# A first chunk taken by tiles, and other banks and another order for the last chunk's projections

## What was changed

It acts at three places.

- Start: the first x chunk is loaded in two halves, with a semaphore each. TensorE runs 14 products of the unit matrix with itself, then transposes tile by tile as each normalised tile is done, and the first up step orders its products so that those that read xT_l come last.
- Chunk 0: the splits of the memories, wo, wq, wk, wv and the norms leave the up steps 4, 5 and 7 on VectorE and are done between the four down tiles (`late_weights`).
- Tail: queries, keys, values, transposes, norms and memory tiles of the last chunk use other banks; values come ahead of keys on TensorE and ScalarE and in the store queue; the transposes no longer wait for an addition; the credit of `mrow_in` is given at the start of the queue's program and not behind the loads of group 1.

```diff
--- before.py
+++ after.py
+WARM = 14
...
-        x0_in, x1_in, xr_in = sem("x0_in"), sem("x1_in"), sem("xr_in")
+        x0_in, x1_in, xr_in = [sem(f"x0_in{i}") for i in range(2)], sem("x1_in"), sem("xr_in")
...
@@ -448,6 +449,8 @@
                 dve.wait_ge(ln.ve_done, n)
                 apart(dve)
             for t in range(CT):
+                if first(n) and t % 2 == 0:
+                    dve.wait_ge(x0_in[t // 2], 16)
                 dve.bn_stats(ln.stats[:, t, :], X[:, chunk * CT + t, :]).then_inc(ln.st_done, 1)
             for t in range(CT):
                 dve.wait_ge(ln.st_done, n * CT + (t + 1))
@@ -482,6 +485,27 @@
                 for t in range(CT):
                     last = pe.transpose(at[k][:, t * P:(t + 1) * P], xn[:, t, k * P:(k + 1) * P], ident[:, :])
                 last.then_inc(ln.xTr_done, 1)
+
+        def pe_first_xT(pe):
+
+            for _ in range(WARM):
+                pe.matmul(bank[3][:, 0:P], ident[:, :], ident[:, :], start=True, stop=True)
+            for t in range(CT):
+                pe.wait_ge(ln_f.xn_done, t + 1)
+                for k in range(DK):
+                    last = pe.transpose(bank[k][:, t * P:(t + 1) * P], xn[:, t, k * P:(k + 1) * P], ident[:, :])
+                    if t == CT - 1:
+                        last.then_inc(ln_f.xTr_done, 1)
+
+        def pe_first_up(pe):
+
+            for w, dst, ready, free in ((wgs, half(0), ffn1.g_ready, ffn1.silu_done),
+                                        (wus, half(2), ffn1.u_ready, ffn1.mul_done)):
+                pe.wait_ge(free.sem, free.after(-2))
+                for n, (a, b, k) in enumerate(((0, 0, 0), (1, 0, 0), (0, 0, 1), (1, 0, 1), (0, 1, 0), (0, 1, 1))):
+                    pe.wait_ge(*((ln_f.xl_done, k + 1) if b else (ln_f.xh_done, k + 1)))
+                    last = pe.matmul(dst, w[a][:, k, 0:P], xT[b][:, k, :], start=n == 0, stop=n == 2 * 3 - 1)
+                last.then_inc(ready.sem, 1)
 
         def act_xT(act, ln, n, at):
             for k in range(DK):
@@ -659,30 +683,31 @@
         main_bank = [bank[i][:, :] for i in range(4)]
 
         def qk_bank(k, o):
-            return tail_bank[o] if k == LAST else main_bank[2 + o % 2]
+            at = (main_bank[2], tail_bank[2], tail_bank[2], tail_bank[3])
+            return at[o] if k == LAST else main_bank[2 + o % 2]
 
         def xT_bank(k):
-            return tail_bank[0:2] if k == LAST else main_bank[2:4]
+            return main_bank[0:2] if k == LAST else main_bank[2:4]
 
         def v_bank(k, t):
-            at = tail_bank[t // 2] if k == LAST else main_bank[t // 2]
+            at = (tail_bank[3], main_bank[2])[t // 2] if k == LAST else main_bank[t // 2]
             return at[:, (t % 2) * D:(t % 2 + 1) * D]
 
         def raw_bank(k):
-            return tail_bank[2] if k == LAST else main_bank[2]
+            return tail_bank[0] if k == LAST else main_bank[2]
 
         def turned_bank(k):
-            return tail_bank[3] if k == LAST else main_bank[0]
+            return tail_bank[1] if k == LAST else main_bank[0]
 
         def rel_bank(k):
-            return tail_bank[2] if k == LAST else main_bank[1]
+            return tail_bank[0] if k == LAST else main_bank[1]
 
         def mem_bank(b, t):
             if (b, t) < (B - 2, CT):
                 return main_bank[2:4] if t % CT == 1 else main_bank[0:2]
             if b == B - 2:
-                return tail_bank[0:2] if t == CT else tail_bank[2:4]
-            return tail_bank[2 * (t % 2):2 * (t % 2) + 2]
+                return tail_bank[2:4] if t == CT + 1 else tail_bank[0:2]
+            return tail_bank[2 - 2 * (t % 2):4 - 2 * (t % 2)]
 
         def down_bank(t):
             return main_bank[3 - t % 2][:, 0:D]
@@ -710,7 +735,9 @@
         def _(sp):
             x_v = x.rearrange("(n p) d -> p n d", p=P)
             out_v = out.rearrange("(n p) d -> p n d", p=P)
-            sp.dma_start(X[:, 0:CT, :], x_v[:, 0:CT, :]).then_inc(x0_in, 16)
+            for i in range(2):
+                tiles = slice(i * CT // 2, (i + 1) * CT // 2)
+                sp.dma_start(X[:, tiles, :], x_v[:, tiles, :]).then_inc(x0_in[i], 16)
             for i in range(UP):
                 cols = slice(i * UW, (i + 1) * UW)
                 sp.dma_start(wg_raw[:, :, cols], wg[:, :, cols]).then_inc(up_in["wg"][i], 16)
@@ -729,7 +756,7 @@
                 sp.dma_start(X[:, c * CT:(c + 1) * CT, :], x_v[:, c * CT:(c + 1) * CT, :]).then_inc(xr_in, 16)
 
 
-            for t in part_out + va_out:
+            for t in part_out + va_out + mrow_in:
                 t.give(sp)
 
             def project_chunk(k):
@@ -760,10 +787,10 @@
                 else:
                     parts(0)
                     parts(1)
+                if k == LAST:
+                    values(range(CT))
                 parts(2)
                 parts(3)
-                if k == LAST:
-                    values(range(CT))
 
             def ones_rows(g):
 
@@ -805,8 +832,6 @@
             ones_rows(1)
 
 
-            mrow_in[0].give(sp)
-            mrow_in[1].give(sp)
             for t in O_out:
                 t.give(sp)
 
@@ -1135,8 +1160,8 @@
                     memory_softmax(k // 2)
             act_xT(act, ln_p, LAST, xT_bank(LAST))
             queries(LAST)
+            values(LAST, range(CT))
             keys(LAST)
-            values(LAST, range(CT))
             norms_T(LAST)
             memory_softmax(B - 1)
 
@@ -1206,19 +1231,23 @@
                         dve.wait_ge(wd_hi, i + 1)
                         dve.tensor_tensor(wds[1][:, rows, :], wd_raw[:, rows, :], wds[0][:, rows, :].bitcast(F32),
                                           ALU.subtract).then_inc(wd_lo, 1)
-                if j == 4:
-                    dve.wait_ge(sp_hi, 1)
+
+            def late_weights(t):
+
+                if t < 2:
+                    m = slice(t * MEM // 2, (t + 1) * MEM // 2)
+                    dve.wait_ge(sp_hi, 2)
+                    dve.tensor_tensor(memTs[1][:, m, :, :], memT_raw[:, m, :, :], memTs[0][:, m, :, :].bitcast(F32),
+                                      ALU.subtract).then_inc(sp_lo, 1)
+                if t == 1:
                     dve.tensor_tensor(wos[1][:, :, :], wqkvo_raw[:, 3, :, :], wos[0][:, :, :].bitcast(F32),
                                       ALU.subtract).then_inc(sp_lo, 1)
-                if j == 5:
-                    dve.wait_ge(sp_hi, 2)
-                    dve.tensor_tensor(memTs[1][:, :, :, :], memT_raw[:, :, :, :], memTs[0][:, :, :, :].bitcast(F32),
+                for i in ((), (), (0, 1), (2,))[t]:
+                    w = (wqs, wks, wvs)[i]
+                    dve.wait_ge(sp_hi, 3 + i)
+                    dve.tensor_tensor(w[1][:, :, :], wqkvo_raw[:, i, :, :], w[0][:, :, :].bitcast(F32),
                                       ALU.subtract).then_inc(sp_lo, 1)
-                if j == 7:
-                    for i, w in enumerate((wqs, wks, wvs)):
-                        dve.wait_ge(sp_hi, 3 + i)
-                        dve.tensor_tensor(w[1][:, :, :], wqkvo_raw[:, i, :, :], w[0][:, :, :].bitcast(F32),
-                                          ALU.subtract).then_inc(sp_lo, 1)
+                if t == 3:
                     dve.wait_ge(sp_hi, 6)
                     dve.tensor_tensor(nrm[1][:, :, :], nrm_raw[:, :, :], nrm[0][:, :, :].bitcast(F32),
                                       ALU.subtract).then_inc(sp_lo, 1)
@@ -1340,7 +1369,6 @@
                         last.then_inc(am_step, 1)
                         dve.wait_ge(am_step, (b * BT + t) * 2 + (m // 2 + 1))
 
-            dve.wait_ge(x0_in, 16)
             dve_stats(dve, ln_f, 0, 0)
             dve_norm(dve, ln_f, 0, 0)
             up_part(0)
@@ -1381,6 +1409,8 @@
                     if k >= 0 and k % 2 and t == 1:
                         raw_sums(k)
                     residual_stats(c, t)
+                    if c == 0:
+                        late_weights(t)
                     if k >= 0 and t == 1:
                         raw_clip(k)
                     if k >= 0 and k % 2 and t == 2:
@@ -1455,9 +1485,10 @@
             queries(LAST)
             start(START[:EARLY])
             memory_add(B - 2, CT + 3)
+            start(START[EARLY:2 * EARLY])
             low(LAST, 2)
             low(LAST, 3)
-            start(START[EARLY:3 * EARLY])
+            start(START[2 * EARLY:3 * EARLY])
             raw_sums(LAST)
             raw_clip(LAST)
             relevance(B - 1)
...
@@ -1511,15 +1542,16 @@
 
             def values(k):
                 for t in range(CT):
-                    if k == LAST and t % 2 == 0:
-                        pe.wait_ge(rest_done.sem, rest_done.after(k * 4 + t // 2))
-                        pe.wait_ge(sf_done.sem, sf_done.after(k * DK + t // 2))
+                    if k == LAST and t == 2:
+                        pe.wait_ge(rest_done.sem, rest_done.after(k * 4))
+                        pe.wait_ge(sf_done.sem, sf_done.after(k * DK))
```

(37 more changed lines are left out.)

## The computation

```python
def _L0_ffn_ref(x, w_gate, w_up, w_down):            # hidden 1024
    gated = silu(x @ w_gate.T) * (x @ w_up.T)
    return gated @ w_down.T

def _L0_attn_ref(x, w_q, w_k, w_v, w_o, gate, memories, memory_norms):
    q, k, v = x @ w_q.T, x @ w_k.T, x @ w_v.T        # 16 heads of 16
    local_out = causal_softmax_attention(q, k, v)
    sigma_q = elu(q) + 1
    a_mem = einsum('bsd,mde->mbse', sigma_q, memories)          # 4 memories
    raw = einsum('bsd,md->mbs', sigma_q, memory_norms)
    w = softmax(raw.mean(axis=-1), axis=0)
    mem_out = einsum('mbse,mb->bse', a_mem / clip(raw, 1e-6)[..., None], w)
    g = sigmoid(gate)
    return (g * mem_out + (1 - g) * local_out) @ w_o.T

x = x + 0.5 * ffn(layernorm(x)); x = x + attn(layernorm(x)); x = x + 0.5 * ffn(layernorm(x))
```

## Baseline

| what | value |
|---|---|
| median of 3 runs | 1287.4 us (1284.09 to 1290.36) |
| the profiled execution's own time | 1288.55 us |
| its span | 1286.8 us |
| TensorE matmul busy | 1235.9 us (96%) |
| VectorE busy | 800.6 us (62%) |
| ScalarE busy | 603.5 us (47%) |
| GpSimd busy | 384.1 us (30%) |

### Profiler output for the unedited kernel

How to read it: one execution, slowest core, us unless ns; L and a number is a source line. 1 busy time by engine, 2 the same in 40 slices (tenths; PEclk the granted TensorE clock), 3 DMA queues, 4 the chain that set the end, 5 groups by cost and what they waited for, 6 DMA issues and landing times. The chain is left out here.

```text
span 1286.8 us, 21622 instructions
## 1 busy us (share of the span) xinstructions
PE 1235.9 (96%) x8055; PEld 868.1 (67%) x8104; DVE 800.6 (62%) x1528; ACT 603.5 (47%) x938; POOL 384.1 (30%) x557
## 2 busy tenths in 40 slices
PE   6999999999999978999999999999987999999998
PEld 5888888888888756344444444444433998889997
DVE  6665555655555468788888888888852444444441
ACT  5363442525153330466666766667665233332222
POOL 2243423424231420222223222222222233322223
PEclk9999999999999989799999999999999999999999
DMA  8020211102020454955556665555011111111100
GB/s 295 1 66 23 77 34 50 62 22 82 1 82 9 105 124 62 140 85 84 84 98 107 97 102 105 84 84 86 28 51 53 50 36 46 41 39 41 50 17 17
DMA packets 85872, 87.41 MB, mean 68 GB/s; under 512 B 16380, under 2 KB 68604, under 8 KB 85500
## 3 DMA queue, kind: packets, MB, share of 16 engines
q1 hardware_dynamic: 85576, 86.01, 31.1%
q10 hardware_dynamic: 192, 0.02, 0.0%
HBM read 51.75 MB, written 33.84 MB: 67 GB/s over the span
## 5 line engine op out<-in xcount | busy, mean ns | idle before, releaser
L1395 DVE TENSOR_REDUCE part_mx<-bank 128x1 f32<-128x512 f32 (+2 forms) x576 | 364.2, 685 | 62.8 <-PE bank L1672 60.5
L1155 ACT ACTIVATE PT<-big 128x1024 f32<-128x1024 f32 (+3 forms) x384 | 298.2, 810 | 189.3 <-PE big L1691 188.6
L560 ACT ACTIVATE silu<-big 128x512 f32<-128x512 f32 x128 | 76.8, 600 | 282.8 <-PE big L502 265.7
L1672 PE MATMUL bank<-K,Q 96*128 96x128 bf16 (+2 forms) x1280 | 200.5, 266 | 8.2 <-DVE part_mx L1395 2.9
L975 POOL TENSOR_SCALAR_AFFINE_SELECT PT<-PT 128x256 f32<-128x256 f32 x256 | 104.3, 411 | 312.0 <-ACT PT L1155 308.6
L1691 PE MATMUL big<-Q,K 99*128 99x512 bf16 (+3 forms) x768 | 189.0, 330 | 5.5 <-ACT PT L1155 3.8
L1672 PEld LDWEIGHTS bank<-K,Q 96*128 96x128 bf16 x1280 | 101.9, 98 | 112.8 <-DVE part_mx L1395 55.4
L1706 PE MATMUL bank<-PT,Vg 128*32 128x512 f32 (+3 forms) x1536 | 164.5, 500 | 1.9 <-ACT PT L1155 1.3
L524 PE MATMUL bank<-wd_h,gT_h 128*128 128x256 f32 x512 | 148.4, 290 | 7.0 <-POOL gT_l L647 6.9
L647 POOL TENSOR_TENSOR gT_l<-silu,gT_h 128x512 fp32r<-128x512 f32 x64 | 84.7, 1324 | 206.3 <-ACT gT_h L566 206.2
L524 PE MATMUL bank<-wd_h,gT_l 128*128 128x256 f32 x512 | 145.2, 284 | 0.0
(11 more groups left out here) (207 smaller groups left out, 1979.9 us busy)
## 6 DMA issues: line engine op xcount, KB each, us to landing
Q<-q_parts SPq DMA_DIRECT2D x192, 64.0 KB, 4.8
K<-k_parts SPq DMA_DIRECT2D x96, 128.0 KB, 5.3
v_groups<-va SPq DMA_DIRECT2D x32, 256.0 KB, 2.4
Vg<-v_groups SPq DMA_DIRECT2D x16, 512.0 KB, 7.8
o_groups<-Osb SPq DMA_DIRECT2D x32, 256.0 KB, 2.4
X<-in_x SPq DMA_DIRECT2D x8, 512.0 KB, 9.3
o_in<-o_groups SPq DMA_DIRECT2D x128, 32.0 KB, 1.8
o_in<-o_sums SPq DMA_DIRECT2D x128, 32.0 KB, 1.8
```

Source lines behind the costliest of these rows:

```text
L560: act.activation(silu[:, j % 2, :], half(j % 2), ACT.Silu).then_inc(f.silu_done.sem, 1)
L1155: act.activation(PT[:, h0:h0 + 2, 0:w], st[:, :, 0:w], ACT.Exp, scale=SCALE).then_inc(p_done.sem, 1)
L1395: dve.tensor_reduce(part_mx[:, g % 2, col:col + (nh - 1) * CT + 1:CT, slot], s, AX.X, ALU.max).then_inc(ring_free.sem, 1)
L1672: last = pe.matmul(s[:, j * nk * P:(j + 1) * nk * P], Q[g][0:PARTS, qt // CT, h0 + j, qt % CT * P:(qt % CT + 1) * P], K[g][0:PARTS, h0 + j ...
```

## A guess before measuring

TensorE was taken to bound the kernel where the change acts, with slack in the first chunk (about 7 us) and last chunk (about 9 to 10). Sum 16.5 us, shaded to 14: 1273.5 us, range 1268 to 1281.

## On the chip

The edit saved 1.6% of the run time.

| | before | after |
|---|---|---|
| median | 1288.31 us of 4 runs | 1268.22 us of 4 runs (1267.05 to 1270.6) |
| ratio after to before | | 0.9843, 95% interval 0.9823 to 0.9863 |
| span of the profiled execution | 1286.8 us | 1265.3 us |
| TensorE matmul busy | 1235.9 us (96%) | 1235.9 us (98%) |

A forecast was written before the change was run, and what follows sets the result against it.

The forecast's parts named there:

- The first chunk: Chunk 0 up to the start of chunk 1: terms summing to 8.1 us, less 1 us, so about 7 us gained.
- the earlier first product: First chunk: the first up product starts near 10.2 us instead of 12.35, about 2.1 us gained.
- the clock: First up products, at half speed until about 16 us: about 1.5 us come back if unit products keep TensorE awake.
- TensorE's idle time: First chunk, 30 to 53 us: TensorE idles 1.4 + 1.5 us behind a full VectorE; moving the weight splits relieves it.
- a dip of the clock: First chunk, 30 to 53 us: a granted clock of 0.89 over 15 us costs 1.6 us.
- The 1 us taken off because the splits would share VectorE with the residuals: First chunk, down stage: 1 us deducted from 8.1 us because the moved splits share VectorE with the residuals.
- The projections of the last chunk: Last batch's first memory tile at about 471.5 to 473 instead of 480.07 us: 7 to 8 us gained.
- The early credit: Last chunk: giving the credit early removes VectorE's 3.33 us wait for the sync queue, said to stand behind 24 loads.
- the 1 us taken off for waits that reappear: Last chunk: 1 us deducted for reappearing waits, leaving about 9 to 10 us for projections and credit together.
- a clock dip or a late store: Whole kernel: the 16.5 us sum shaded to 14, as a clock dip or late key store can take some back.
- The way to a slower kernel: Moved splits delay chunk 1's memories_wo 3 us, late key parts hold attention loads; with clock dip 1290 us; over 0.5% slower: 0.02.

## Review

### Why the prediction was right in direction and short in size

The main cause of the measured outcome is that TensorE no longer waits and no longer runs at half speed in two places: in the first chunk, where it started late and then stood behind VectorE's weight splits, and in the last chunk's projections, where the keys waited 3.86 us for VectorE's additions. The kernel is 20.1 us faster (ratio 0.9843, 0.9823 to 0.9863) with the same 1235.9 us of matmuls; by the traces 8.9 us are gained before chunk 1 starts and 12.8 us between the end of layer 1 and VectorE's adding of the second memory tile of the last batch (below: the second addition), and all of it reaches the second layer. Put back one at a time, the weight splits cost 3.4 us, the missing unit products 2.6, the late credit 5.0 and the old projections 7.6 us in the traces (1.2, 2.3, 3.0 and 6.8 by the medians). The prediction was 1273.5 us, a gain of 14; its range, from 1268, held the 1268.22 by 0.2 us, less than the runs scatter, so that it did is in part luck.

**The first chunk, forecast 7 us, measured 8.9.** It was summed as 2.1 for the earlier first product, 1.5 for the clock, 2.9 for TensorE's idle time and 1.6 for a dip of the clock, less 1.
- The first product came 2.6 us sooner (12.35 to 9.71). Some 0.7 us of that is the first half of x landing sooner (the statistics on VectorE start at 3.52 us and not 4.27); the rest is the product no longer standing behind both low parts of x. These two were not put back by themselves.
- The step between the first and the second up step became shorter by 1.5 us (4.47 to 2.95), as forecast. Taking away the unit products alone delayed the second step by 2.4 us and chunk 1 by 2.6, so more than this term hangs on them. At the half-speed level TensorE's products of 512 columns are 0.43 us apart, and 0.23 at the other; where such products stand in the tail of the kernel before, the granted clock is 0.50 (464.47 to 469.80 us), 1.2 GHz of the full 2.4. The Trainium skill, "TensorE: Matmul & The Clock Gate", Part 1, says that TensorE begins cold at 1.2 GHz and reaches 2.4 GHz after sustained activity. This case's traces agree in their spacing: with the unit products the eight transposes took 1.04 us, without them 1.97.
- The jam on VectorE was real. With the splits put back alone, VectorE was full from 30 to 34 us, TensorE idled 2.9 us, and chunk 1 started 3.4 us later. From the second up step to chunk 1 the change gained 4.8 us, where the two terms for the idle time and the dip made 4.5; the dip of 1.6 us was there in the kernel before and not in the kernel with the splits put back.
- The 1 us taken off because the splits would share VectorE with the residuals is the step that failed: the rows of the kernel before already show VectorE busy for only 7.93 of the 15.00 us from 38 us on, and in the kernel after, between the down tiles VectorE still idled 0.4 to 0.7 us in front of most residuals, and TensorE idled nowhere from 30 us to the end of the chunk.

**The projections of the last chunk, forecast 7 to 8 us.** The first memory tile of the last batch was forecast at 471.5 to 473 on the clock of the kernel before; 463.00 plus the 8.95 us gained earlier is 471.95, so 8.1 us. The size was right; the reason was half right, as it named free banks, values first and no wait for the additions together. With the old banks and all their waits, but values ahead of keys, the kernel took 1268.51 us, against 1268.22; with old banks and old order it took 1274.97. In the traces the order alone brought back 5.4 of the 7.6 us. The order is what pays: the values are work that TensorE can do while VectorE finishes the additions. The banks show in one trace, with 2.2 us, of which 0.9 are an earlier start of the keys and some 1.4 a difference in the clock. The value stores, which the prediction named as a cause beside the keys, did not show: with them alone turned round in the old order the time stayed at 1274.95 us, and the trace has 0.2 us for them at the first addition.

**The early credit (a semaphore signal that VectorE waits for and that the queue gives), forecast 3.3 us less 1, measured 4.7 between the first memory tile and the second addition.** The row of the wait, 3.33 us, was read rightly (the queue had 20 loads to issue there, not 24 as the prediction said); but the first memory tile ahead of it had run seven products at half speed in the kernel before, 1.4 us, and did not after. No wait came back, so the 1 us taken off for waits that reappear was a second deduction without a row behind it. With the credit alone put back, the wait was 5.26 us and the time 1271.18: the wait ends when the queue has issued its loads, so it is not a fixed price, and the faster the work ahead of it, the more of it is seen. Without this part, the gain in the projections would have been paid back in part.

**The sum.** The terms made 16.5 us and were shaded to 14 for a clock dip or a late store. Measured were 21.7 us in the trace and 20.1 in the medians; the profiled execution of the changed kernel was the fastest of its four. The three deductions, 1 + 1 + 2.5 us, had no row of the profile behind them, and they are 4.5 of the 6 us that the forecast missed.

**The way to a slower kernel** that the prediction named did not come. It was that the moved splits would delay the products of memories and wo in chunk 1, and that the later key stores would hold back the loads for the attention. TensorE was busy for 34.50 of 34.50 us from 44.5 us on, and the attention started 21.74 us sooner, as far ahead as the second addition. The loads of the second head group were issued from 463.95 to 473.3 us, long before that.

What stays open: the changed parts' shares in the medians are blurred by the clock in the first 15 us of the attention. It was 0.69 in the profile of the changed kernel and 1.00 in those with the splits put back and without the unit products, which got 1.5 us back there. What sets it wasn't tried. Nor was it tried whether fewer unit products do as well, or what the two halves of the first load bring by themselves.

### What to carry to other kernels

When an engine waits for another one in the middle of a dense stretch, look first for work of its own that is ready and can be moved into the wait; here that brought 5.4 of 7.6 us, with no buffer changed. Move work off a full engine to the nearest stretch in which its row shows idle time; take something off the sum for sharing only where a row shows that the stretch is full, which here it did not. A credit or a wait that stands in a queue's program behind long issues costs what the queue still has to issue when the waiter comes, so every speed-up ahead of it makes it dearer: put it at the front.

### What the runs showed of the hardware

- The granted clock did not follow idle time in a simple way. In the kernel before, TensorE's timeline in the first down tile reads:

```profile
41.66 0.39 PE L524 MATMUL bank<-wd_h,gT_h 128*128 128x256 f32 x1 [0.89 <-POOL gT_l L647]
...
42.90 0.38 PE L524 MATMUL bank<-wd_h,gT_h 128*128 128x256 f32 x1 [0.61 <-POOL gT_l L647]
...
43.51 0.41 PE L524 MATMUL bank<-wd_h,gT_h 128*128 128x256 f32 x1
43.72 0.41 PE L524 MATMUL bank<-wd_l,gT_h 128*128 128x256 f32 x1
```

  Two gaps of under 1 us, and then products 0.21 us apart where they are 0.12 apart at full speed; the clock was 0.89 from 38 to 53 us. With the splits put back into the changed kernel TensorE idled just as long (2.86 us in both) and the clock stayed at 1.00.
- At the start of the attention the clock was 0.68 to 0.74 over 15 us in six of the eight profiles and 1.00 in the other two, with the same work; the attention took 464.1 us in the changed kernel, one of the six (501.62 to 965.75), and 462.6 in the two at 1.00 (505.72 to 968.30, and 503.39 to 965.95).
- A 128 x 128 product of the unit matrix with itself in float32 stands in the trace as two matmul records; 14 of them took 5.95 us from a cold start, 0.43 us each on average.
- The column of the granted clock does not show the slow start. In the kernel before, products of 512 columns are 0.43 us apart in both of these stretches, and it reads 1.00 in the first and 0.50 in the second:

```profile
12.35:15.50 3.15, 3.15 (x7) 2.48 (x8) 0.00 (x0) 0.18 (x1) 0.00 (x0) 1.00 1.08 347
464.47:469.80 5.33, 5.33 (x13) 3.84 (x14) 0.69 (x1) 0.60 (x1) 0.77 (x1) 0.50 0.07 25
```
